# Gated o turned by VectorE and the DMA queues, not TensorE, and the output projection moved beside the next query projection

**Profile.** How to read it: one execution, slowest core, us unless ns; L and a number is a source line. 1 busy time by engine, 2 the same in 40 slices (tenths; PEclk the granted TensorE clock), 3 DMA queues, 4 the chain that set the end, 5 groups by cost and what they waited for, 6 DMA issues and landing times.

```text
span 1418.7 us, 22843 instructions
## 1 busy us (share of the span) xinstructions
PE 1395.2 (98%) x9196; PEld 1154.3 (81%) x9196; DVE 975.8 (69%) x1757; ACT 460.7 (32%) x869; POOL 464.7 (33%) x376
## 2 busy tenths in 40 slices
PE   7999999999999999999999999999999999999998
PEld 5788888888788888888888888888888888888776
DVE  6866666677766757567865766767776666767787
ACT  5323223233322322223332232223422222223356
POOL 2222233233332333224433323323432332322155
PEclk9999999999999999999999999999999999999999
DMA  6101202123111202112320211122121021202233
GB/s 248 55 29 42 74 27 76 52 76 104 67 60 45 75 27 70 46 67 90 105 75 23 75 45 38 60 75 98 59 89 61 24 75 45 70 28 68 68 104 119
DMA packets 39558, 97.01 MB, mean 68 GB/s; under 512 B 4384, under 2 KB 4512, under 8 KB 35616
## 3 DMA queue, kind: packets, MB, share of 16 engines
q1 hardware_dynamic: 36864, 90.85, 19.2%
q10 hardware_dynamic: 2592, 4.72, 0.9%
HBM read 74.58 MB, written 20.97 MB: 67 GB/s over the span
## 4 chain that ended last, share of the span: by engine, by line
PE 92%; DVE 3%; POOL 2%; issue 1%; ACT 1%; DMA 0%; POOLq 0%; SPq 0%; DVEq 0%; ACTq 0%
PE bank_kg L973 25%; PE bank_qv L973 13%; PE bank_a L973 12%; PE bank_t L1005 6%; PE bank_wo L1244 4%; PE bank_a L1031 4%; PE bank_c L1251 3%; PE bank_qv L990 3%; PE bank_qv L993 3%; PE bank_qv L992 3%; PE bank_wo L1218 3%; PE bank_wo L1149 2%; PE bank_e L1015 2%; PE bank_wo L1222 2%; PE bank_wo L1153 1%
## 5 line engine op out<-in xcount | busy, mean ns | idle before, releaser
L480 POOL TENSOR_TENSOR rms<-var,minus_half 128x4 f32<-128x4 f32 x64 | 65.2, 1019 | 554.2 <-DVE var L940 554.2
L973 PE MATMUL bank_kg<-w_hi,hs_hi 128*128 128x512 f32 x504 | 209.8, 416 | 0.4 <-DVE w_lo L683 0.4
L973 PE MATMUL bank_kg<-w_lo,hs_hi 128*128 128x512 f32 x504 | 199.1, 395 | 0.0
L973 PE MATMUL bank_kg<-w_hi,hs_lo 128*128 128x512 f32 x504 | 198.8, 394 | 0.0
L973 PE MATMUL bank_a<-wo_hi,oT 128*128 128x512 f32 x512 | 174.8, 402 | 1.4 <-DVE oT L683 1.4
L990 PE MATMUL bank_qv<-hs_hi,w_hi 128*128 128x256 f32 x496 | 144.0, 290 | 0.7 <-issue 0.7
L455 POOL TENSOR_TENSOR kv<-rope_a,rope_b 128x512 f32<-128x512 f32 x64 | 82.7, 1291 | 172.3 <-DVE rope_b L713 172.3
L993 PE MATMUL bank_qv<-hs_hi,w_lo 128*128 128x256 f32 x496 | 138.6, 279 | 0.0
L992 PE MATMUL bank_qv<-hs_lo,w_hi 128*128 128x256 f32 x496 | 138.5, 279 | 0.0
L450 POOL TENSOR_TENSOR qT<-rope_a,rope_b 128x512 f32<-128x512 f32 x64 | 83.1, 1298 | 158.3 <-DVE rope_b L725 158.3
L923 DVE TENSOR_TENSOR part<-bank_a,part 128x512 f32<-128x512 f32 x63 | 43.6, 692 | 120.4 <-PE bank_a L973 119.9
(11 more groups left out here) (205 smaller groups left out, 3108.0 us busy)
## 6 DMA issues: line engine op xcount, KB each, us to landing
w_raw<-w_groups SPq DMA_DIRECT2D x28, 1024.0 KB, 5.0
x_scratch<-part SPq DMA_DIRECT2D x64, 256.0 KB, 2.0
hs_raw<-hs_cols SPq DMA_DIRECT2D x63, 256.0 KB, 2.8
part<-x_scratch SPq DMA_DIRECT2D x48, 256.0 KB, 3.2
part<-hs_rows SPq DMA_DIRECT2D x16, 256.0 KB, 3.3
w_raw<-x_scratch SPq DMA_DIRECT2D x16, 256.0 KB, 3.2
out<-gate ACTq DMA_DIRECT2D x8, 256.0 KB, 2.0
w_raw<-w_groups SPq DMA_DIRECT2D x6, 256.0 KB, 6.3
```

Source lines behind the costliest of these rows:

```text
L480: pool.tensor_tensor(rms[:, :], var[:, :], minus_half[:, :], ALU.pow).then_inc(rms_made, 1)
L973: mm = pe.matmul(dst, x, y, start=start and n == 0, stop=stop and n == 2, **kw)
```

**Old kernel.**

| what | value |
|---|---|
| median of 3 runs | 1420.28 us (1419.38 to 1420.48) |
| the profiled execution's span | 1418.7 us |
| TensorE (PE) busy | 1395.2 us, 98% |
| VectorE (DVE) busy | 975.8 us, 69% |
| ScalarE (ACT) busy | 460.7 us, 32% |
| GpSimd (POOL) busy | 464.7 us, 33% |
| TensorE share of the chain of waits | 92% |
| longest wait of TensorE, at the start for the first weights | 6.6 us |
| HBM read and written | 74.58 MB and 20.97 MB |

**Reference program.**

```python
q = hs @ Wq.T; k = hs @ Wk.T; v = hs @ Wv.T; g = hs @ Wg.T      # rope on q and k
s = clip(hs @ Ws1.T @ Ws2.T + bs2); es = exp(s); enz = exp(-cumlogsumexp(s))
A = tril(q @ k.T * scale);   ok = enz * (A @ es);   qv = softmax(ok)
W2 = tril((qv * enz) @ es.T);   o = W2 @ v
o_n = o * rsqrt(mean(o * o) + EPS) * g_norm_weight
o_g = o_n * (g * sigmoid(g))
x = layernorm(x + o_g.reshape(B, T, H * DV) @ Wo.T)
x = layernorm(x + ffn(x))
```

**Modification.**

- `turn_blocks` on VectorE transposes gated o in 32x32 blocks. Four DMAs write the blocks to `o_scratch` in HBM in turned order, and a fifth reads the result back as `oT_raw`. The four TensorE transposes go.
- In chunks 0 to 2 of a batch (`out_is_late`) the output projection of step i-1 comes at the end of step i, into `bank_t`, just ahead of the next step's query projection; the gate projection comes right behind the value projection, and the transposes of prob behind that. In chunk 3 the order stays, without the transposes of o.
- Wo is loaded and split once per group, not once per batch.

```diff
+            def turn_o(j):
+                sp.wait_ge(o_blocks_made, j)
+                to = o_dram.rearrange("(b r) (a x) -> a r b x", r=32, x=P)
+                for a in range(4):
+                    sp.dma_start(to[a], o_blocks[32 * a:32 * a + 32, :].rearrange("r (b x) -> r b x", x=P)
+                                 ).then_inc(o_blocks_out, 16)
+                sp.wait_ge(o_blocks_out, 64 * j)
+                sp.dma_start(oT_raw[:, :], o_dram).then_inc(oT_in, 16)
...
 # ScalarE, in a step
-                    from_bank(oT_hi, bank_t[:, :], oT_mm, i - 1, oT_hi_made)
...
                 if left:
                     exp_s((c + 1) % 2, n)
+                if i > 1:
+                    if i == 2:
+                        act.wait_ge(ws2_made, 6)
+                    if i > 2:
+                        act.wait_ge(out_mm, i - 2)
+                    from_bank(per_block(oT_hi), turned_blocks(oT_raw), oT_in, 16 * (i - 1), oT_hi_made)
+                if left:
                     from_bank(kv_of((c + 1) % 2, 1), per_head(bank_qv[:, :]), v_mm, n, v_made)
...
 # VectorE
+            def turn_blocks(j):
+
+                dve.wait_ge(o_norm_made, j)
+                if j > 1:
+                    dve.wait_ge(o_blocks_out, 64 * (j - 1))
+                dve.transpose(blocks_first(o_blocks[:, :]), blocks(o_gated[:, :])).then_inc(o_blocks_made, 1)
...
             def step(u, g, b, c, last, left):
                 i, n = done(u, c), done(u, c, 1)
+                if c and i > 2:
+                    add_part(i - 2, bank_t)
+                if i > 1:
+                    turn_blocks(i - 1)
                 if last and c == 3:
                     w_split_half(WV, g * 4 + 3, 0)
                 if i + 2 <= STEPS:
                     dve.wait_ge(k_summed, i)
                     rotate_q(i + 2, bank_qv)
...
+                if out_is_late(c):
...
+                    low_oT()
...
+                    scale_pT()
+                    make_gate((c + 1) % 2, n)
+                    mask_w2(i)
+                    make_enz((c + 1) % 2, n, False)
+                else:
+                    low_oT()
+                    scale_pT()
...
+                    add_part(i - 1, bank_a)
+                    mask_w2(i)
...
 # TensorE, behind the products of okT in a step
-                if i > 1:
-                    pe.wait_ge(o_norm_made, i - 1)
-                    transposes(o_gated).then_inc(oT_mm, 1)
...
 # TensorE, behind the value projection in a step
+                if out_is_late(c):
+                    project_gate()
+                    turn_prob()
+                    turn_k()
+                    pe.wait_ge(esT_made, i)
+                    turn_es(nxt, n)
+                    w2_products()
...
+                    o_products()
...
+                    scores(n)
+                    project_out(bank_t)
+                else:
+                    turn_prob()
+                    project_out(bank_a)
+                    w2_products()
+                    if left:
+                        pe.wait_ge(esT_made, i)
+                        turn_es(nxt, n)
+                        project_gate()
+                        turn_k()
...
+                    o_products()
+                    if left:
+                        pe.wait_ge(part_made, i - 1)
+                        scores(n)
```

More of the change, by code:

```diff
@@ L111, in gated_slot_attention_block @@
         o_gated = sb("o_gated", F)
+        o_blocks, oT_raw = sb("o_blocks", F), sb("oT_raw", F)
         oT = sb("oT", 2 * F, F32R)
@@ L214, in gated_slot_attention_block, with parts_of, out_is_late, blocks @@
         LOOP_STORES = [STEPS // 2, STEPS // 2]
-        def parts_of(slot, n):
-            return n - 1 if slot == 0 else n
+        def parts_of(j):
+            return (j + 1) // 2
+        def out_is_late(c):
+            return c < CB - 1
+        def blocks(ap):
+            return ap.rearrange("p (h b x) -> p h b x", h=HG, x=32)
+        def blocks_first(ap):
+            return ap.rearrange("p (b h x) -> p h b x", h=HG, x=32)
+        def kT_bank(c):
+            return bank_a if out_is_late(c) else bank_t
         def done(u, c, ahead=0):
@@ L288, in half_of, with per_block, turned_blocks @@
             return (n - 1) // 2, (n - 1) % 2
+        def per_block(ap):
+            return ap.rearrange("p (h a x) -> p h a x", h=HG, x=32)
+        def turned_blocks(t):
+            return t[:, :].rearrange("p (a h x) -> p h a x", h=HG, x=32)
         def per_head(ap, n=HG):
@@ L396, in step @@
                     load_w(WG, g + 1)
[L397 to L403, removed]
+                if c and i > 2:
+                    store_part(i - 2)
+                if i > 1:
+                    turn_o(i - 1)
+                if c == 1 and last:
+                    sp.wait_ge(wo_hi_made, g + 1)
+                    sp.wait_ge(wo_lo_made, g + 1)
+                    load_w(WK, g + 1)
                 if c == 2 and last:
@@ L406, in step @@
                     load_w(WV, g + 1)
[L408 to L415, removed]
+                if i > 2:
+                    sp.wait_ge(stored[i % 2], parts_of(i - 2) * 16)
+                load_x(i % 2, hs_rows[i - 1] if i <= CHUNKS else x_dram[i])
+                if not out_is_late(c):
+                    store_part(i - 1)
                 if c == 3 and last:
@@ L621, in step @@
                     u_hi(i + 3, 2)
-                if i > 1:
-                    if i == 2:
-                        act.wait_ge(ws2_made, 6)
-                    from_bank(oT_hi, bank_t[:, :], oT_mm, i - 1, oT_hi_made)
+                if c == 1 and b == 0:
+                    if g:
+                        act.wait_ge(out_mm, i - 2)
+                    act.wait_ge(w_in[0], wo_in(g) * 16)
+                    copy(wo_hi[:, :], w_raw[0][:, :], gn).then_inc(wo_hi_made, 1)
                 if last and c == 1:
@@ L654, in step, with turned_es, gate_and_k, square_o @@
                     hs_split(i + 4)
-                if left:
+                def turned_es():
+                    act.wait_ge(w2_mm, i)
                     from_bank(esT[:, :], esT_acc, esT_mm, n, esT_made)
+                def gate_and_k():
                     act.wait_ge(g_mm, n)
                     act.activation(gate[(c + 1) % 2][:, :], bank_kg[:, :], ACT.Tanh, scale=0.5).then_inc(th_made, 1)
[L659 to L665, removed]
+                    from_bank(kT[:, :], kT_bank(c)[:, :], kT_mm, n, kT_made)
+                def square_o():
+                    act.wait_ge(o_mm, i)
+                    act.activation(by_parity(o_sq[:, :]), paired(1), ACT.Square).then_inc(o_squared, 1)
+                if out_is_late(c):
+                    gate_and_k()
+                    turned_es()
                     act.wait_ge(states_mm, carried(u, c))
@@ L903, in step @@
                                          ).then_inc(eps_scaled, 1)
[L904 to L929, removed]
-                    make_gate((c + 1) % 2, n)
+                def scale_pT():
+                    dve.wait_ge(pT_mm, i)
+                    dve.tensor_tensor(pT[:, :], bank_t[:, 0:H], enzT[:, :], ALU.mult).then_inc(pT_made, 1)
@@ new lines, in low_oT @@
+                def low_oT():
+                    if i > 1:
+                        lo(per_block(oT_lo), turned_blocks(oT_raw), per_block(oT_hi), oT_hi_made, i - 1, oT_lo_made)
+                if out_is_late(c):
+                    if i == 1:
+                        first_lo(WG, 2, 4)
+                    if c == 1 and b == 0:
+                        dve.wait_ge(wo_hi_made, g + 1)
+                        dve.scalar_tensor_tensor(wo_lo[:, :], w_raw[0][:, :], gn, wo_hi[:, :].bitcast(F32),
+                                                 ALU.mult, ALU.subtract).then_inc(wo_lo_made, 1)
+                    if last and c == 1:
+                        w_split(WQ, g * 4 + 1)
+                    if left == CB - 1:
+                        scale_ffn()
+                    if left == CB - 2:
+                        split_ffn()
+                    low_oT()
+                    if left == 1:
+                        tick(0, 0)
+                        tick(1, 1)
+                    scale_pT()
+                    make_gate((c + 1) % 2, n)
+                    mask_w2(i)
+                    make_enz((c + 1) % 2, n, False)
+                else:
+                    low_oT()
+                    scale_pT()
+                    if last and c == 3:
+                        w_split(WG, g * 4 + 4)
+                    if not left:
+                        tick(3, 3)
+                    add_part(i - 1, bank_a)
+                    mask_w2(i)
+                    if not left:
+                        x1T_split(2, 2)
+                    if left:
+                        make_enz((c + 1) % 2, n, True)
+                        make_gate((c + 1) % 2, n)
@@ L1001, in project, with transposes @@
                 return mm
-            def transposes(src, n=HG, apart=P):
-                for h in range(n):
```

(61 more changed lines are left out.)

55 lines of the change are left out of this document (29 added, 26 removed).

**Forecast.** TensorE was taken to bound the loop, busy 98% of the span. Savings of 38 us less 32 us of added waits gave 6 us faster: 1413 us, range 1398 to 1425.

**Outcome.** The kernel now needs 0.81% more time.

The changed kernel takes 1432.33 us (median of 4 runs, 1429.93 to 1434.01); the kernel before takes 1420.27 us on the same chip. The ratio is 1.0081, with a 95% interval of 1.0069 to 1.0094: 0.8% slower. The profiled execution is the fastest of the four: its span is 1428.1 us, 9.4 us longer than that of the kernel before.

A forecast was written before the change was run, and what follows sets the result against it.

The forecast's parts named there:

- The gain: TensorE: four transposes gone, 0.41 us over 63 steps, 26 us; joined products, 0.25 us over 48 steps, 12 us; together 38 us.
- The wait in the fourth chunk: Output projection right behind value projection: TensorE waits 1.4 us for oT, copied behind the exp of es, 15 times: 21 us.
- the length of the round trip through HBM: Transfers of turned gated o: two short trips, said to fit within the several microseconds they have; no cost in the sum.
- The wait in the first chunk: VectorE's block turn, 0.7 us, pushes the query rotation back 1.2 us; about 0.35 reaches TensorE, 16 times: 6 us.
- the third term of what is added: Steps other than first and fourth chunks: turned prob needed almost at once, 0.1 us in 48 steps: 5 us.
- The way named to a slower kernel: Block turn takes twice 0.7 us, or transfers queue behind weight loads; waits grow 14 us, to about 1428 us; slower: 0.19.

**Why the prediction was wrong.**

I forecast 1413 us, 6 us faster by the sum; the kernel is 12 us slower. The main cause of the loss is the place where oT, the turned gated o, is now made: ScalarE's copy (its high half) and VectorE's low half stand behind other work, and TensorE waits for them and for what stands behind them on VectorE. Two moves alone, with the block turn and the transfers as they are, take 25.7 us off and make the change a gain (1406.7 us): oT made earlier in the fourth chunks, and VectorE's weight splits (the making of the low halves of weights) cut in two. The main cause of the miss is narrower. Of these waits the one in the fourth chunks was in the sum and came as forecast; the one in the steps in which VectorE also splits weights, and the one in the last step, were not. With the new order kept and TensorE's transposes put back the kernel takes 1409.7 us, 10.8 us less than before; the block turn and its transfers make that 1432.3 us.

- **The gain: right, as a net figure.** I counted 0.41 us for four transposes and 0.25 us for products that join others, less 0.1 us for a turned prob that is needed at once, so 0.56 us in an undisturbed step. The third chunks are 0.56 us shorter in the trace, and with the transposes put back 0.16 us. That shows 0.41 and the difference of the other two; no run shows 0.25 and 0.1 apart.
- **The wait in the fourth chunk: right.** I priced the wait for the low half of oT, made behind the exp of es, at 1.4 us in 15 steps. It is 1.37 us, and the steps are 1.0 us longer as the sum had it. Copying oT earlier in these steps, the transfers untouched, brought the kernel from 1432.3 to 1413.9 us. So the length of the round trip through HBM, the obvious rival, is not the cause there: the data had landed 2.5 us before anyone took it up. It is not far off, though. With the copy moved ScalarE waits for the landing, and in three of 12 steps a late one took from 0.1 us to all of the gain and more.
- **The wait in the first chunk: right in size.** I priced the block turn at 0.7 us and its effect on TensorE at 0.35 us; the turn takes 0.71 us, and 11 of the 16 first chunks gain 0.35 us less than the third ones. The three of the first group do not have this wait.
- **The step that failed:** the third term of what is added, "in the other steps the turned prob is needed almost at once, 0.1 us in 48 steps". It prices the wait for the scaled prob by an undisturbed step. In 7 second chunks VectorE makes the low half of Wo or of the next Wq ahead of the low half of oT and of the scaled prob, and in the new order TensorE needs the scaled prob 0.75 us after it has turned prob, no longer an output projection (2.9 us) later. There TensorE waited some 1.4 us, not 0.1. The prediction had looked at these splits only for the ones that go ("Splitting Wo once per group frees ScalarE and VectorE, off the path"), and that is so: with that part alone the kernel before takes 1420.7 us. The ones that stay came onto the path. Making them in two parts, one behind the masking, took 8.2 us off (1424.1 us).
- **Inside that wait, an instruction that I priced by its old rows:** the low half of oT takes 0.69 us from a PSUM bank, and from SBUF too where VectorE has SBUF to itself. In these 7 steps a GpSimd instruction on SBUF runs beside it, and it takes 1.75 us. By the rows this makes about 1.06 us of the 1.4. With TensorE's transposes put back, which take oT from PSUM 5 us earlier, the weight splits at the same place cost TensorE nothing.
- **Terms put at nothing:** the last step, where TensorE waits 3.3 us for oT, as little work is left to hide the round trip behind; the first step, 0.96 us longer, because the gate projection comes sooner and waits 2.2 us for the low half of the first Wg (this belongs to the new order, and with TensorE's transposes put back it is there too, 1.07 us); and the last steps of the groups, 1.7 to 2.2 us longer where the sum had 1.0. In these the block turn pushes the split of the next Wv, and TensorE waits 0.5 us longer for it than in the kernel before. Behind one of these waits the clock halved for 3.4 us, which made the step 0.5 us longer than the others.
- **The count.** By classes of steps the sum missed 9.9 us in the second chunks, 2.5 in the fourth, 0.6 in the first and 2.8 ahead of and behind the loop, 15.8 us from the forecast of 6.4 less to the 9.4 more of the profiled span. The other 2.7 us of the measured 12.1 lie between the profiled run and the median; the two slowest of the four runs have the lower mean clock (0.995 against 0.998).
- **The way named to a slower kernel was another one.** I named a slow block turn or transfers queued behind weight loads, and about 1428 us. The number came close, by luck: the turn took 0.71 us and the read back 2.7 us at the median, 3.2 at most.

The change is worth having once its waits are gone: with oT copied earlier in the steps with an early output projection, the output projection moved to the end of 12 more steps and the splits in two parts it takes 1399.6 us, 1.4% faster than the kernel before, and 10.2 us faster than the same order with TensorE's transposes.

**What to carry to other kernels.**

When work leaves the engine that bounds a loop, the gain is its length times the steps, but each new hand-over to an engine in program order costs whatever stands ahead of it there. Price the irregular steps (weight changes, first and last steps) one by one, as they hold the long instructions. When a consumer is moved nearer to its producer, list what was between them on the other engines too, and put long work that is not urgent behind the short work that TensorE is about to need. When an input moves from PSUM to SBUF, look at what GpSimd does beside that instruction.

**What the runs showed of the hardware.**

- A VectorE instruction with two SBUF inputs and a GpSimd instruction on SBUF did not run side by side. The one that had begun kept its length (2.34 us for the low half of Wo), and the later one ended about its own length behind it: 1.75 us instead of 0.69 on VectorE, 2.39 instead of 1.28 and 1.99 instead of 1.04 on GpSimd, for 128x512 elements. A VectorE instruction on 128x4 elements took 0.70 us instead of 0.15 when it started during one.
- Each of four DMAs of 64 KB in 512-byte pieces took 1.8 us at the median from issue to landing, and the way through HBM, from the first write's issue to the landing of the read back, 5.7 us (773.24 to 779.0).
- A wait of TensorE of 1.67 us was followed by 3.4 us at 1.2 GHz in one step, and two equal waits in the same profile were not. The runs of one kernel, 1403.3 to 1408.7 us, go with their mean clocks of 1.000 to 0.996.
